# Attention's first pass on packs of 64 rows a head, two heads in the array's halves

## The edit

The first pass gets packs of its own, `q_pass1` and `k_pass1`: 8 pairs instead of 9 (the product of the two last parts is left out of the maximum), so 64 rows a head, and two heads one above the other on the 128 partitions, in a ring of two items. Their 16 transfers an item come on top of the 18. A unit is now two heads by at most 512 keys for every query tile, one head in rows 0 to 63 and the other in rows 64 to 127 of the array, still 24 units an item. Where a query tile has more than 512 keys, the maxima of the far keys go to `rowmax_far`, and one more VectorE operation joins them. The second pass's packs are in a ring of three items instead of four. The first pass of item 0 waits for its own packs only; the order of SyncE's transfers at the start is changed.

```diff
-PACK_RING = 4
+PACK_RING = 3
+PAIRS1 = PAIRS[:8]
+PACKED1 = 16 * 2 * len(PAIRS1)
...
+def pack_pass1(sp, g, i, done):
+    b, lo = i // 4, 4 * (i % 4)
+    cols = slice(2 * T * (i % 2), 2 * T * (i % 2 + 1))
+    for r, pair in enumerate(PAIRS1):
+        for qk, dst in ((0, g.q_pass1), (1, g.k_pass1)):
+            sp.dma_start(dst[r:P:len(PAIRS1), cols].rearrange("p (h t) -> p h t", t=T),
+                         g.parts_dram[pair[qk], qk, D * lo:D * (lo + 4), b * T:(b + 1) * T].rearrange("(h p) t -> p h t", p=2 * D)
+                         ).then_inc(done, 16)
...
-    UNITS = [(qt, [h, h + 1]) for qt in range(4) for h in (0, 2)] + [(qt, [h]) for qt in range(4, TB) for h in range(4)]
+    UNITS = [(qt, h, lo) for qt in range(TB) for h in (0, 2) for lo in range(0, (qt + 1) * P, 512)]
...
         def pe_unit(pe, i, u):
-            qt, heads = UNITS[u]
+            qt, h, lo = UNITS[u]
             buf = bank_free(pe, ("max", i, u))
             if u == 0:
-                after(pe, packed, i, PACKED, 0)
-            keys = (qt + 1) * P
-            for n, h in enumerate(heads):
-                for lo in range(0, keys, 512):
-                    w = min(512, keys - lo)
-                    bank = n + lo // 512
-                    diag = lo + w == keys
-                    last = pe.matmul(buf[:, bank, 0:w], q_at(i, h, qt * P, P, KROWS), k_at(i, h, lo, w, KROWS),
-                                     start=True, stop=not diag)
-                    if diag:
-                        last = pe.matmul(buf[:, bank, w - P:w], g.ident16, g.mask_tok16, start=False, stop=True)
+                if first(i):
+                    pe.wait_ge(packed1_first, PACKED1)
+                else:
+                    after(pe, packed1, i, PACKED1, 0)
+            w = min(512, (qt + 1) * P - lo)
+            diag = lo + w == (qt + 1) * P
+            at = (2 * (i % 2) + h // 2) * T
+            for a in range(2):
+                half = slice(64 * a, 64 * a + 64)
+                last = pe.matmul(buf[:, a, 0:w], g.q_pass1[half, at + qt * P:at + qt * P + P], g.k_pass1[half, at + lo:at + lo + w],
+                                 start=True, stop=not diag)
+            if diag:
+                for a in range(2):
+                    last = pe.matmul(buf[:, a, w - P:w], g.ident16, g.mask_tok16, start=False, stop=True)
             last.then_inc(sc1_ready, 1)
...
         def dve_unit(dve, i, u):
...
-            dve.tensor_reduce(rowmax[:, h:h + n, qt], src, X, ALU.max).then_inc(sc1_reduced, 1)
+            out = rowmax[:, h:h + 2, qt] if lo == 0 else rowmax_far[:, h:h + 2, qt - 4]
+            dve.tensor_reduce(out, buf[:, :, 0:w], X, ALU.max).then_inc(sc1_reduced, 1)
...
+            after(dve, sc1_reduced, i, NU, NU)
+            dve.tensor_tensor(rowmax[:, :, 4:TB], rowmax[:, :, 4:TB], rowmax_far[:, :, :], ALU.max).then_inc(max_joined, 1)
...
+                pack_pass1(sp, g, 0, packed1_first)
                 pack(sp, g, 0, packed_first)
+                pack_pass1(sp, g, 1, packed1)
+                sp_stores(sp, 1)
                 pack(sp, g, 1, packed)
-                sp_stores(sp, 1)
                 for i in range(ITEMS):
                     sp_max(sp, i)
                     if i + 2 < ITEMS:
                         if i + 2 == 4:
                             sp.wait_ge(stored[1], 16 * 6)
+                        sp.wait_ge(packed1, PACKED1 * (i + 1))
+                        pack_pass1(sp, g, i + 2, packed1)
                         sp.wait_ge(packed, PACKED * (i + 1))
                         after(sp, sc2_ready, i, 4 * NS, (3 - PACK_RING) * 4 * NS)
                         pack(sp, g, i + 2, packed)
```

More of the change, by code:

```diff
@@ L172, in attention_and_ffn @@
     sc1_reduced = new_sem("sc1_reduced")
+    max_joined = new_sem("max_joined")
     max_turned = new_sem("max_turned")
@@ L237, in attention_and_ffn @@
     packed = new_sem("packed")
+    packed1_first = new_sem("packed1_first")
+    packed1 = new_sem("packed1")
     with ExitStack() as ctx:
@@ L246, in attention_and_ffn @@
         v_now = [sb(f"v_now{i}", [P, 4, TB, 32]) for i in range(2)]
-        rowmax = sb("rowmax", [P, 4, TB])
+        rowmax, rowmax_far = sb("rowmax", [P, 4, TB]), sb("rowmax_far", [P, 4, TB - 4])
         max_part = sb("max_part", [32, 3, P], BF16)
@@ L532, in pe_max @@
             buf = bank_free(pe, ("top", i, 0))
-            after(pe, sc1_reduced, i, NU, NU)
+            after(pe, max_joined, i, 1, 1)
             pe.transpose(buf[0:32, 0, 0:P], rowmax[:, :, :].rearrange("p r t -> p (r t)"), g.ident).then_inc(max_turned, 1)
@@ L567, in pe_item @@
         def pe_item(pe, i):
+            if first(i):
+                pe.wait_ge(packed_first, PACKED)
+            else:
+                after(pe, packed, i, PACKED, 0)
             after(pe, max_row, i, 16, 16)
@@ L651, in dve_unit @@
         def dve_unit(dve, i, u):
-            qt, heads = UNITS[u]
-            h, n, keys = heads[0], len(heads), (qt + 1) * P
+            qt, h, lo = UNITS[u]
+            w = min(512, (qt + 1) * P - lo)
             after(dve, sc1_ready, i, NU, u + 1)
@@ L930, in _ @@
                 pe.wait_ge(g.s_mask, 3)
-                pe.wait_ge(packed_first, PACKED)
                 for u in range(NU):
@@ L2270, in recurrent_two_layer_kernel @@
                 g.kpack = sb(scope, "kpack", [96, PACK_RING * 4 * T], BF16)[:, :]
+                g.q_pass1 = sb(scope, "q_pass1", [P, 4 * T], BF16)[:, :]
+                g.k_pass1 = sb(scope, "k_pass1", [P, 4 * T], BF16)[:, :]
                 g.v_aug = sb(scope, "v_aug", [P, B * H * TB * D])[:, :]
```

## The computation

```python
B, T, C = 2, 1024, 128          # 16 heads of 8 features
q = (x @ W_dq.T @ W_uq.T).reshape(B, T, nh, hs)
q_lat = jnp.einsum('bqhd,hdl->bhql', q, k_eff)
attn = jnp.einsum('bhql,bkl->bhqk', q_lat, c_kv) / sqrt(hs)
attn = jnp.where(causal[None, None], attn, -jnp.inf)
attn = jax.nn.softmax(attn, axis=-1)
y_lat = jnp.einsum('bhqk,bkl->bhql', attn, c_kv)
y = jnp.einsum('bhql,hld->bqhd', y_lat, v_eff).reshape(B, T, C)
```

## Baseline

| what | before |
|---|---|
| median of 3 runs | 1282.17 us (1277.8 to 1282.35) |
| profiled execution, its time and span | 1279.28 us, 1277.3 us |
| TensorE busy over the span | 1148.0 us (90%) |
| VectorE busy | 860.8 us (67%) |
| ScalarE busy | 659.3 us (52%) |
| first pass of item 0: first matmul, maxima sent to DRAM | 44.00 us, 71.35 us |
| second pass of item 0: first matmul | 75.2 us |
| maxima of items 0 and 7 start to be split | 69.9 us, 390.7 us: (390.7 - 69.9) / 7 = 45.8 us an item |
| 119 to 163 us: busy of TensorE, VectorE, ScalarE | 39.29, 39.53, 28.12 of 44 us |
| 295 to 339 us: the same | 39.06, 34.66, 28.30 of 44 us |
| 150 to 350 us: VectorE's maxima wait for TensorE | 30.5 us, 29 times |

### Its profile

How to read it: one execution, slowest core, us unless ns; L and a number is a source line. 1 busy time by engine, 2 the same in 40 slices (tenths; PEclk the granted TensorE clock), 3 DMA queues, 4 the chain that set the end, 5 groups by cost and what they waited for, 6 DMA issues and landing times.

```text
span 1277.3 us, 36079 instructions
## 1 busy us (share of the span) xinstructions
PE 1148.0 (90%) x14934; PEld 692.6 (54%) x14934; DVE 860.8 (67%) x2196; ACT 659.3 (52%) x1190; POOL 360.2 (28%) x346
## 2 busy tenths in 40 slices
PE   5678898889898678998999999999999999999996
PEld 3333334434443344655665666566566656658894
DVE  4668878687777457776777667777766777754634
ACT  3136665565566445444564554555555545444542
POOL 2001101111112200343454333344333333431414
PEclk9669999998999877998999999999999999989999
DMA  3311034101000000000000000000000000034882
GB/s 112 121 40 40 17 115 138 40 1 40 3 1 3 19 20 2 5 11 8 24 12 11 17 15 9 4 20 9 2 6 17 9 4 19 3 117 145 246 279 74
DMA packets 53120, 56.71 MB, mean 44 GB/s; under 512 B 6017, under 2 KB 40029, under 8 KB 52957
## 3 DMA queue, kind: packets, MB, share of 16 engines
q1 hardware_dynamic: 51197, 52.08, 13.5%
q0 software_dynamic: 1024, 2.10, 0.5%
q10 hardware_dynamic: 736, 0.23, 0.1%
HBM read 42.56 MB, written 11.73 MB: 43 GB/s over the span
## 4 chain that ended last, share of the span: by engine, by line
PE 49%; DVE 7%; issue 3%; POOL 2%; ACT 2%; DMA 2%; SPq 0%; POOLq 0%; DVEq 0%; ACTq 0%
PE lt_pa L1253 10%; PE lt_pb L1323 7%; PE lt_pb L1332 7%; PE lt_pn L1273 5%; PE lt_pn L1269 3%; PE lt_pj L1868 2%; PE lt_pst L1291 2%; PE lt_pj L1237 2%; PE lt_pj L1230 2%; PE lt_pj L1217 2%; PE lt_pb L1313 2%; DVE lt_a_m L1529 1%; DMA moe_sorted_out<-lt_sum_space 1%; POOL lt_xs L2191 1%; PE lt_pb L1302 1%
## 5 line engine op out<-in xcount | busy, mean ns | idle before, releaser
L637 ACT ACTIVATE probs<-p 128x512 f32<-128x512 f32 (+3 forms) x384 | 178.8, 491 | 146.8 <-PE p L544 115.1
L662 DVE TENSOR_REDUCE rowmax<-p 128x2 f32<-128x256 f32 (+5 forms) x192 | 177.0, 953 | 66.8 <-PE p L528 66.0
L1529 DVE TENSOR_TENSOR lt_a_m<-lt_pa,g_tri_incl 128x512 f32<-128x512 f32 x192 | 132.6, 690 | 102.0 <-PE lt_pa L1253 101.3
L1253 PE MATMUL lt_pa<-lt_by_parity 32*64 32x128 f32 x3072 | 175.3, 298 | 14.4 <-DVE lt_a_m L1529 11.0
L1706 POOL TENSOR_TENSOR lt_rstd<-lt_rstd,g_minus_half 128x4 f32<-128x4 f32 x48 | 49.1, 1023 | 366.5 <-DVE lt_rstd L1569 366.5
L1253 PEld LDWEIGHTS lt_pa<-lt_by_parity 32*64 32x64 f32 x3072 | 80.4, 132 | 127.6 <-DVE lt_a_m L1529 56.2
L541 PE MATMUL p<-g_qpack,g_kpack 75*128 75x512 bf16 (+3 forms) x384 | 125.8, 341 | 16.3 <-ACT probs L637 8.0
L525 PE MATMUL p<-g_kpack,g_qpack 72*128 72x512 bf16 (+3 forms) x384 | 109.3, 359 | 16.4 <-DMA g_kpack<-parts_dram 8.1
L1323 PE MATMUL lt_pb<-lt_y_t,lt_w 128*128 128x512 f32 x192 | 102.5, 637 | 0.8 <-ACT g_attn L1449 0.8
L1408 ACT ACTIVATE lt_feature_space<-lt_pj,g_cols_neg 128x512 f32<-128x512 f32 x48 | 32.9, 686 | 128.1 <-PE lt_pj L1209 84.9
L541 PEld LDWEIGHTS p<-g_qpack,g_kpack 75*128 75x128 bf16 x384 | 37.5, 99 | 108.8 <-ACT probs L637 63.0
(11 more groups left out here) (317 smaller groups left out, 2267.9 us busy)
## 6 DMA issues: line engine op xcount, KB each, us to landing
lt_by_parity<-in_L_ffn_routed_w_dram SPq DMA_DIRECT2D x48, 384.0 KB, 4.0
g_qpack<-parts_dram SPq DMA_DIRECT2D x72, 64.0 KB
g_kpack<-parts_dram SPq DMA_DIRECT2D x72, 64.0 KB
moe_sorted_x<-g_zeros SPq DMA_DIRECT2D x6, 512.0 KB, 6.7
lt_w<-in_L_attn_W_dram SPq DMA_DIRECT2D x12, 256.0 KB, 2.6
lt_sum_space<-moe_sorted_x SPq DMA_DIRECT2D x24, 128.0 KB, 4.0
moe_sorted_out<-lt_sum_space SPq DMA_DIRECT2D x24, 128.0 KB, 4.1
parts_dram<-probs SPq DMA_DIRECT2D x6, 256.0 KB, 3.3
```

What stands on the lines that cost most here:

```text
L637: act.activation(probs[:, 4 * (s % 2) + r, P * j:512], p2[n % 2][:, P * j:512], ACT.Exp).then_inc(exp_done, 1)
L662: dve.tensor_reduce(rowmax[:, h:h + n, qt], src, X, ALU.max).then_inc(sc1_reduced, 1)
L1253: last = pe.matmul(pa[64 * par:64 * par + 64, bank, P * slot:P * slot + P], k_t[k % 2][rows_, CH * ch:CH * ch + CH], qz[k % 2][rows_, par: ...
L1529: dve.tensor_tensor(a_m[:, ch % 2, :, :, :, :].rearrange("p b s w i -> p b (s w) i"), pa[:, :, 0:VAR * CH].rearrange("p r (v i) -> p r v i ...
```

## Measured

Change in run time: +2.4%.

The changed kernel takes 1310.9 us (median of 4 runs, 1310.73 to 1312.47) against 1282.19 us: the ratio is 1.0235, with a 95% interval of 1.0212 to 1.0258. It is 29 us slower.

A forecast was written before the change was run, and what follows sets the result against it. The attention stage, about 75 to 436 us, was taken to act, with TensorE, VectorE and ScalarE handing PSUM banks round. Sum: 1282 - 11 (overlap) + 2 (join) + 10 (later start) = 1283 us, range 1270 to 1295.

The forecast's parts named there:

- no change that counts: Whole kernel: 1283 us against 1282 us; chances given were same 0.42, slower 0.31, faster 0.27.
- The join adds about 0.3 us to each item's chain, 2 us lost: Attention stage, one VectorE join an item: about 0.3 us more on each item's chain, 2 us lost in all.
- The second head runs beside the first, 11 us gained: First-pass matmuls on TensorE: about 0.11 us saved a mean unit, 18 us at most, 0.6 of it counted.
- The second pass starts 10 us later: Start: item 0's row maxima queue behind SyncE's transfers and leave at 81.3 us, not 71.35; 10 us lost.
- the earlier first pass, which I had written off: Start: the first pass beginning 1.4 us earlier was said not to help.
- VectorE loses nothing: First pass's reductions, 177.0 us on VectorE, keep their count and sizes; it gains one join an item.
- a ring of three costs nothing: Second pass's packs: no cost, since each pack still comes an item ahead.
- The range: Whole kernel: 1270 to 1295 us around the forecast of 1283 us.

## Review

### Why the prediction was wrong

I forecast 1283 us, in a range of 1270 to 1295 us, and no change that counts. The kernel takes 1310.9 us. The main cause is the join of the far maxima, 0.17 us of VectorE work an item, issued behind other VectorE work: issued right behind the last reduction, the same kernel takes 1292.2 us, 19 us less (17 us by the ratios to the kernel before, 1.0103 and 1.0235). The second cause is the order of SyncE's transfers at the start: with item 0's maxima ahead of item 1's packs the kernel takes 1297.1 us, 14 us less (12 us by the ratios). With both mended it takes 1284.2 us, a ratio of 1.0026 (0.9993 to 1.0058) to the kernel before.

- **"The join adds about 0.3 us to each item's chain, 2 us lost": the step that failed.** I priced the operation and not its place. The operation stands in VectorE's queue behind four feed-forward operations and a normalisation, in item 2 for 2.05 us, and TensorE stands still for 3.30 us instead of 1.18. Over items 1 to 7 the waits grow by 5.9 us. The rest came by the clock. In item 2 TensorE was busy 1.51 of 4 us and then had the lower clock (1.2 GHz) for 21 us. Over the items it spent 67 us there, against 32 us before the change, and the items took 375.5 us against 358.0 us; with the join early it spent 37 us there, and the items took 362.2 us. One operation at this place added to the kernel before costs 14 us by itself (ratio 1.0106, 1.0059 to 1.0154). That the clock carries the greater part is shown by eight useless matmuls put into each of these stops: the gap to the transposition was as long (3.42 us in item 2, against 3.52), the granted clock over the items rose from 0.91 to 0.97, the items took 361.3 us, and the kernel took 1297.6 us, 13 us less (16 us by the ratios). The Trainium skill says of this gate, in "TensorE: Matmul & The Clock Gate", What's actually happening, that the clock is set by how busy TensorE has been of late, and that the lower one is the default. The trace agrees in item 2: 0.51 granted behind the stop of 3.30 us, and 1.00 at the same place before, behind one of 1.18 us. It is not so at every stop: behind one of 2.94 us in item 5 the clock stayed at 1.00, and behind one of 1.63 us in item 7 it was the lower one for 17 us.
- **"The second head runs beside the first, 11 us gained": wrong, nothing was gained.** The overlap is real (70.1 us busy instead of 109.3). But a unit on halves stands between matmuls on the whole array, and the two changes of kind cost what the overlap saves: 0.48 us a unit of two heads by 512 keys, either way (at each change the weights are loaded only when their matmul starts, and about one load of 0.10 us comes on top). With both repairs the items take 358 us, as before the change. With the late join kept, the new units on whole-array packs (ratio 1.0207, first exponential at 78.1 us) were no faster or slower beyond the spread than those on halves with item 0's maxima sent first (1.0138, at 72.1 us). I had looked at the overlap in a stage where thousands of tiled matmuls follow each other, and not at what stands on either side of a pair here.
- **"The second pass starts 10 us later": right.** The first exponential came 8.6 us later, and the maxima left at 79.58 us where I had 81.3; a transfer of the new packs takes 0.63 us to issue, not 0.70. With the maxima sent ahead of item 1's packs the first exponential came 12.5 us earlier, 3.9 us ahead of the kernel before: the earlier first pass, which I had written off, then counts.
- **"VectorE loses nothing" and "a ring of three costs nothing": right.** VectorE is busy 862.3 us instead of 860.8. No second pass but item 0's shows a wait for a transfer among TensorE's waits, and with both repairs the ring of three is still in and the kernel is level (ratio 1.0026).
- **The range.** It held only the sum of what lies on the chain. Where TensorE stopped, the clock fell in most items, and so the stops together cost more than their length: 5.9 us more of waiting went with 17.5 us more in the items. My range had no term for that.

By the ratios the two repairs give 12 and 17 us alone and 27 us together, which agrees within the spread of the runs (1277.5 to 1294.3 us for the kernel with both). The 5.7 us behind the stage were not settled. From the last transposition to the end the profiled executions took 843 us before (1277.3 - 434.0), 849 us after (1309.1 - 460.1), and 842 to 854 us in the profiled executions of the six experiments, with the same instructions. A difference of 6 us lies within that spread.

### What to carry to other kernels

Price a small new operation by where it stands in its engine's queue, and by who stops until it is done. An operation that another engine waits for belongs right behind its last input, and a transfer that the next stage waits for belongs ahead of those that are needed later. Read the granted clock behind each stop of TensorE, and add it up over the whole stage: behind a stop of about 3 us stood between 0 and 21 us at half the clock, and filling the stops gave most of the time back. Half-array pairs saved nothing here, where each pair stands alone between whole-array matmuls; look at the distance between starts, not at the busy time.

### What the runs showed of the hardware

- Half-array matmuls of two heads ran fully side by side (two records of 512 columns in 0.39 us), but the step from a whole-array mask to the pair took 0.15 us, where a whole-array matmul followed a mask in 0.06 us. The weights of the pair and of the whole-array matmul behind it were loaded only when these themselves started (loads at 306.20 and 306.52 us, matmuls at 306.20 and 306.53 us), where between whole-array matmuls the load stood beside the mask ahead (load at 300.39 us, matmul at 300.45 us).
- Adding work made the kernel faster: 56 matmuls of 512 columns, 1.9 us for eight, took the time from 1310.9 to 1297.6 us.
- The time at the lower clock behind a stop of TensorE isn't set by the stop's length alone: 3.30, 3.25, 3.02 and 2.94 us were followed by 21, 10, 7 and 0 us, and 1.63 us by 17 us.
- One and the same kernel has runs at different mean clocks, and its time goes with them: the kernel with both repairs took 1277.47 us at 0.949 and 1294.29 us at 0.931.
